# Two-layer graph network on one core: another order at the program's start and where the first pass hands over to the second

## The chip, the cores and the metric

The kernel runs on one core of a Trainium2 chip. The metric is the device time of one execution in microseconds. The core has five engines that run their own instruction streams and wait for one another by semaphores: TensorE (PE), VectorE (DVE), ScalarE (ACT), GpSimd (POOL) and SyncE (SP). DMAs are issued by SP, ACT or POOL.

## The reference

100,000 nodes with 128 features each (`x`), 25,000 edges (`src`, `dst`, sorted by `dst`, with 128 attributes each). Two layers, each in front of it a layer norm without weights and a relu, and each added to its input:

```python
h = relu(layernorm(x))                        # layer 0
m = relu([h[src], h[dst], edge_attr] @ msg_W1 + b) @ msg_W2 + b
agg = segment_sum(m, dst)
u = relu([h, agg] @ upd_W1 + b) @ upd_W2 + b
x = x + (layernorm(h + u) * gamma + beta)
h = relu(layernorm(x))                        # layer 1
m = relu([h[src], edge_attr] @ W1a + b) @ W1b + b
agg = segment_sum(m, dst) / max(count(dst), 1)
x = x + relu([h, agg, u_graph] @ W2a + b) @ W2b + b
```

Only nodes that are the `dst` of some edge have an `agg` other than zero.

## The kernel before

**Two passes.** The first pass goes over all nodes and computes both layers for each as if it had no edges, and goes over all edges and computes layer 0 properly for each edge's `dst` node. The rows of x after layer 0 go to a scratch in HBM (`x1_scratch`): the node rows in front, the edge rows behind. The second pass goes over the edges only, gathers the rows of `src` from the scratch (`src_row` says from which row), computes layer 1 for each edge's `dst` node, and scatters the rows over `out`. It may write a row only after the first pass has stored `out`, and may gather only after every row of the scratch is stored.

**Tiling.** A node group `p` has 1024 nodes in a tile of 128 x 1024 (98 groups, `NP`); an edge group `e` has 512 edges (49 groups, `EG`). All sums over equal `dst` are made along the edge list by a scan on DVE.

**First pass.** A loop over steps s = -4 ... 102 is written on each engine, and each engine has a list of pieces of different groups per step. Per node group: load x (SP, four buffers `n_x`), statistics of x (`stats`, `variances` on DVE, root on ACT, `invert` on DVE), `norm` on ACT to `n_xn` (eight activations), transposes to psT, relu to `n_hT`, product u in psU, relu `n_uT`, product d in psD, `hb` (POOL adds a bias row to `n_xn`), sum t = `n_xn` + psD on DVE, statistics of t, `affine` (16 instructions of DVE; N["zb"]) to `n_x1`, POOL's accumulating DMA adds x to it, store to the scratch by SP. Then layer 1 from statistics of x1 over transposes, products v1 (psV) and v0 (psU) with relus `n_v1T`, `n_v0T` on ACT, product o in psD, sum `n_out` on DVE, store by SP. Per edge group, spread over even and odd steps: two gathers of four tiles by POOL, norms, transposes to psU, product m, relu `a_mT`, scan to `a_sum`, product u, relu `a_uT`, product o in the lower half of psV, sum `a_t`, statistics, `affine` to `a_new`, POOL's sum with x, store.

The statistics of one step (36 columns: x, t, x1 of node groups, three kinds of an edge group) form a batch with one root and one `invert` (S["var"], S["sd"], S["norms"]).

**Lists.** At the start DVE derives index lists and counts: `lists_first` in step -2 (flags of equal neighbours, two scans of 49 x 512), `lists_second` and `lists_third` in step -1 (between them PE's `fold_first` and `fold_second`, small products; the last instruction of `lists_third` is a reciprocal of 49 x 512, `rcount`, used by the second pass), `bias_split` in step 0. Its results leave by SP's DMAs in steps 0 to 2.

**Second pass.** Another loop, over i = -4 ... 51, behind `first_phase_done` on every engine: it waits for all `out` sums, all `a_new` and all stores (lines 188 to 193). POOL issues four gathers for edge group i+3, an addition for i+1, four scatters for i-3. DVE: scan and product with the reciprocal counts (i-1), `invert` and eight normalisations (line 898) for i+1, statistics for i+2, sum `b_new` for i-2. PE: product m (W1as, psV), product u (W2as, psD), product z (W1bs, psU), transposes of the next group to psT, product d to psU. Its tiles `b_...` are halves of the rooms that the first pass used.

Names in the rows: `room` is any of the 27 tiles of 128 x 1024, `a_room` any of 17 of 128 x 512; `an_...` are statistics of the first pass, `bn_...` of the second. Line numbers that return: 672 statistics, 689 and 691 `invert`, 699 and 707 `affine`, 835 sum t, 819 `n_out`, 887 and 889 scan and product of the second pass, 916 `b_new`, 927 gather, 931 scatter, 941 `hb`, 1021 POOL's addition of the second pass.

## Time and profile before

| | us |
|---|---|
| runs (3) | 2334.18 to 2339.32, median 2338.78 |
| profiled execution, its own time | 2340.09 |
| its span in the trace | 2338.3 |
| mean granted clock of PE | 0.987 |
| busy: PE, DVE, POOL, ACT | 2209.0, 1950.4, 1877.9, 1607.0 |

The first pass lasts until about 1738 us, the second from there to 2333. A timeline gives the start of a group of like instructions, its duration, engine, line, operation, output and inputs, and in brackets how long the engine sat idle before it and what ended that. `x8` is the number of instructions; for PE a multiplication in f32 counts double. SPq rows are DMA issues. The matmul times are pipelined, so a row may begin a little before the one ahead ends.

### The profile page before, as it was taken

What the parts mean: (1) busy time and instruction counts of PE and PEld (TensorE: products, weight loads), DVE (VectorE), ACT (ScalarE), POOL (GpSimd) and SP (SyncE); (2) the same over time, 40 slices, a digit from 0 to 9 for tenths busy, and PEclk for the clock granted to TensorE, in tenths of its full rate; (3) what the DMA queues carried; (4) which work ended last, traced back from release to release, by engine and by line L of the source; (5) the groups of instructions that cost most, each with busy time, mean ns of one, the idle gap of its engine ahead of it and who ended that gap; (6) DMA issues with size and microseconds to landing.
All of it is one profiled execution on the core that took longest, in us unless ns stands there. A gap on an engine that the chain in (4) does not pass through costs nothing.

```text
span 2338.3 us, 38040 instructions
## 1 busy us (share of the span) xinstructions
PE 2209.0 (94%) x11138; PEld 1446.2 (62%) x11138; DVE 1950.4 (83%) x7314; ACT 1607.0 (69%) x3092; POOL 1877.9 (80%) x1527
## 2 busy tenths in 40 slices
PE   3899999999999999999999999999968999999997
PEld 2566666666666666666666666666644555555554
DVE  7899999999999999999999999999847677677663
ACT  3688888888888888888888888888833433334332
POOL 5788888888888888888888888888627888888876
PEclk8999999999999999999999999999989999999999
DMA  5546555564655556465555646555444444444441
GB/s 147 142 135 175 165 157 159 163 182 142 175 164 157 159 164 183 140 175 163 157 159 163 183 139 176 163 158 150 126 132 125 140 132 132 134 140 132 133 132 55
DMA packets 185564, 351.16 MB, mean 150 GB/s; under 512 B 37833, under 2 KB 90839, under 8 KB 185358
## 3 DMA queue, kind: packets, MB, share of 16 engines
q1 hardware_dynamic: 131150, 245.61, 31.2%
q0 software_dynamic: 51744, 101.48, 19.9%
q8 instruction: 90, 1.47, 0.3%
q10 hardware_dynamic: 2464, 1.64, 0.2%
q14 instruction: 116, 0.95, 0.2%
HBM read 220.91 MB, written 129.25 MB: 150 GB/s over the span
## 4 chain that ended last, share of the span: by engine, by line
PE 81%; POOL 9%; issue 5%; DVE 2%; ACT 1%; DMA 1%; POOLq 0%; SPq 0%; ACTq 0%; DVEq 0%
PE psD L353 17%; PE psU L331 16%; PE psV L331 16%; PE psT L326 8%; PE psD L344 8%; POOL out L931 4%; POOL room L927 4%; PE psD L331 3%; PE psD L350 3%; PE psU L326 2%; PE psV L451 2%; PE psU L344 2%; PE psV L452 2%; PE psV L344 2%; PE psV L450 1%
## 5 line engine op out<-in xcount | busy, mean ns | idle before, releaser
L531 ACT ACTIVATE room<-room,an_shift,an_rstd 128x128 f32<-128x128 f32 x1568 | 623.1, 483 | 10.1 <-DVE an_shift L691 7.0
L672 DVE BATCH_NORM_STATS2 an_stats<-room 128x6 f32<-128x128 f32 x2352 | 481.4, 277 | 9.3 <-DMA room<-x 5.9
L353 PE MATMUL psD<-W2bs,room 128*128 128x128 f32 x3136 | 402.1, 281 | 0.0
L353 PEld LDWEIGHTS psD<-W2bs,room 128*128 128x128 f32 x3136 | 364.8, 191 | 44.4 <-issue 44.4
L931 POOL DMA_INDIRECT row_map_scratch<-edge_row,rowidx x196 | 294.2, 1501 | 59.7 <-issue 59.7
L326 PEld LDWEIGHTS psT<-ident,room 128*128 128x128 f32 x1960 | 230.4, 142 | 172.0 <-issue 163.4
L927 POOL DMA_INDIRECT src_row<-row_map_scratch,srcc x196 | 286.4, 1461 | 59.7 <-issue 59.7
L326 PE MATMUL psT<-ident,room 128*128 128x128 f32 x1960 | 256.3, 274 | 45.7 <-ACT room L531 25.1
L941 POOL TENSOR_TENSOR room<-room,free_b 128x1024 f32<-128x1024 f32 x98 | 232.2, 2369 | 38.1 <-DVE room L707 23.0
L521 ACT ACTIVATE room<-psT 128x1024 f32<-128x1024 f32 (+1 forms) x294 | 251.3, 873 | 11.2 <-PE psT L326 11.2
L927 POOL DMA_INDIRECT room<-x_scratch,src_row x196 | 197.0, 1005 | 75.8 <-issue 57.0
L931 POOL DMA_INDIRECT out<-room,rowidx x196 | 205.1, 1046 | 61.8 <-issue 52.6
L927 POOL DMA_INDIRECT a_room<-x,dstc x196 | 193.0, 985 | 61.7 <-issue 55.4
L927 POOL DMA_INDIRECT a_room<-x,srcc x196 | 193.2, 986 | 59.3 <-issue 59.2
L835 DVE TENSOR_TENSOR room<-room,psD 128x1024 f32<-128x1024 f32 x98 | 119.6, 1221 | 120.7 <-PE psD L344 120.7
L699 DVE SCALAR_TENSOR_TENSOR room<-room,an_mean,free_b 128x128 f32<-128x128 f32 x784 | 215.9, 346 | 1.7
L707 DVE SCALAR_TENSOR_TENSOR room<-room,an_rstd,free_b 128x128 f32<-128x128 f32 x784 | 213.7, 343 | 0.0
L522 ACT ACTIVATE room<-psV,cols 128x512 f32<-128x512 f32 x98 | 62.0, 684 | 214.6 <-PE psV L331 214.6
L344 PEld LDWEIGHTS psD<-upd_W2s,room 128*128 128x128 f32 x1568 | 189.9, 195 | 26.3 <-issue 23.5
L331 PE MATMUL psU<-room,upd_W1s 128*128 128x512 f32 x392 | 188.4, 604 | 13.9 <-ACT room L521 13.9
L344 PE MATMUL psD<-upd_W2s,room 128*128 128x128 f32 x1568 | 194.2, 278 | 1.2 <-ACT room L522 1.2
L331 PE MATMUL psV<-room,W2as 128*128 128x512 f32 x392 | 185.2, 595 | 3.1 <-ACT room L521 2.2
(118 smaller groups left out, 3943.9 us busy)
## 6 DMA issues: line engine op xcount, KB each, us to landing
room<-x SPq DMA_DIRECT2D x98, 512.0 KB
room<-x POOLq DMA_DIRECT2D x98, 512.0 KB, 6.3
x_scratch<-room SPq DMA_DIRECT2D x98, 512.0 KB, 3.4
out<-room SPq DMA_DIRECT2D x98, 512.0 KB, 4.2
a_room<-edge_attr_T SPq DMA_DIRECT2D x49, 256.0 KB, 3.5
a_same<-same_scratch SPq DMA_DIRECT2D x49, 256.0 KB, 3.2
x_scratch<-a_room SPq DMA_DIRECT2D x49, 256.0 KB, 4.6
room<-x_scratch SPq DMA_DIRECT2D x49, 256.0 KB, 3.0
```

Source lines behind the costliest of these rows:

```text
L326: last = pe.transpose(tile(ps, j), tile(src, j), ident[:, :])
L331: last = pe.matmul(ps, weights[:, row, h * P:(h + 1) * P], part, start=(k == 0), stop=(k == len(parts) - 1))
L344: last = pe.matmul(tile(ps, j), tile(part, j), weights[:, h, :], start=(h == 0), stop=(h == len(parts) - 1))
L353: last = pe.matmul(tile(ps, j), tile(part, j), weights[:, h, :], start=False, stop=(h == len(parts) - 1 and j == first + TILES - 1))
L521: return act.activation(out_, in_, ACT.Relu)
L531: last = act.activation(tile(dst, j), tile(src, j), func, bias=an.shift[r][:, c:c + 1], scale=an.rstd[r][:, c:c + 1])
L672: last = dve.bn_stats(norms.stats[b % 2][:, first + j, :], tile(src, j))
L699: last = dve.scalar_tensor_tensor(out=tile(t, j), in0=tile(t, j), scalar=an.mean[r][:, c:c + 1], in1=gamma_b, op0=ALU.subtract, op1=ALU.mult)
L707: last = dve.scalar_tensor_tensor(out=tile(dst, j), in0=tile(t, j), scalar=an.rstd[r][:, c:c + 1], in1=beta_b, op0=ALU.mult, op1=ALU.add)
L927: pool.indirect_dma_start(out=dst, out_offset=None, in_=table, in_offset=bass.IndirectOffsetOnAxis(ap=idx, axis=0)).then_inc(semaphore, 16)
L931: pool.indirect_dma_start(out=table, in_=src, in_offset=None, out_offset=bass.IndirectOffsetOnAxis(ap=idx, axis=0), bounds_check=n_nodes - ...
L941: return pool.tensor_tensor(tiles(t), tiles(t), row.unsqueeze(1).broadcast_to([P, n, P]), ALU.add)
```

## The change

**Start.** SP sends the load of x(0) in front of the lists, x(1) behind them. ACT computes one root of one column (`first_root`) after its third DMA issue and issues the loads of W1as and W1bs in step -1 rather than at the start. DVE does `invert` of the first batch in front of `lists_first`, and the statistics of group 1 behind it. PE does the product u of group 0 in front of `fold_first`. ACT's roots of steps -2 and -1 come at the end of the step. POOL's `hb` of group 0 comes in step -1. `lists_third` moves to the end of DVE's step 0, `bias_split` to step 1, and SP's DMAs of their results one step later. The counts' maximum with 1 is written to a tile of its own (`row_rcount`), its reciprocal is made in four parts of 49 x 128 in steps 8 to 11, and stored in step 98.

**Hand-over.** `TAIL` is 98, `LAST` 48. The o-product of the last edge group moves from step 98 to step 97 and from psV to psT, its sum and statistics from steps 98 and 99 to step 98, its `affine` from step 100 to 99, POOL's sum and SP's store with it. `first_phase_done` is gone: POOL's gathers wait for the stores of the scratch alone, its first scatter for the stores of `out`. The first two rounds of the second pass on DVE and ACT and the transposes of edge group 0 on PE are written into steps 99 to 101, and SP's first loads into step 100. The tiles of the second pass are assigned to other rooms, so that none of them is in use by then.

```diff
+        rcount = row_room("_rcount")
...
-        b_xs, b_xd, b_xb, b_new = take_half(4), take_half(4), take_half(4), take_half(4)
-        b_xsn, b_xdn, b_attrT, b_sT, b_dT = take_half(2), take_half(2), take_half(2), take_half(2), take_half(2)
-        b_mT, b_uT = [take_half(2), take_half(2)], [take_half(2), take_half(2)]
-        b_zT, b_sum, b_agg, b_same, b_rcount = take_half(2), take_half(2), take_half(2), take_half(2), take_half(2)
...
+        b_xs, b_xd = halves_of(n_x[0:2]), halves_of(n_x[2:4])
+        b_xsn, b_xdn, b_attrT, b_sT = (halves_of([r]) for r in (n_xn[0], n_xn[1], n_t[0], n_t[1]))
+        b_dT, b_zT = halves_of([n_hT[0]]), halves_of([n_hT[1]])
+        b_mT = [halves_of([n_uT[h]]) for h in range(2)]
+        b_same, b_rcount, b_xb, b_sum, b_agg = map(whole, (a_xs, a_attrT, a_xd, a_xdn, a_sum))
+        b_uT = [halves_of([n_v0T[h]]) for h in range(2)]
+        b_new = halves_of(n_x1[0:2])
...
-        def first_phase_done(eng):
-            eng.wait_ge(N["out"], NP)
-            eng.wait_ge(A["new"], EG)
-            all_landed(eng, n_x1_stored, NP)
-            all_landed(eng, n_out_stored, NP)
-            all_landed(eng, a_stored, EG)
...
+            load_x(0)
             sp.dma_start(dstc[:, :, :], dst_cols).then_inc(lists_in, 16)
             sp.dma_start(srcc[:, :, :], src_cols).then_inc(lists_in, 16)
-            load_x(0)
             sp.dma_start(nextc[:, :, :], next_cols).then_inc(next_in, 16)
-            load_x(1)
             sp.dma_start(dstr, dst_rows).then_inc(rows_in, 16)
             sp.dma_start(prevr, prev_rows).then_inc(rows_in, 16)
+            load_x(1)
...
+                if s == NP:
+                    sp.wait_ge(L["rcount"], 1 + RCOUNT_PARTS)
                     sp.dma_start(rcount_d, rcount).then_inc(L["rcount_out"], 16)
...
+                if s == TAIL + 1:
+                    store_x1_edge(LAST - 1)
+                if s == TAIL + 2:
+                    store_x1_edge(LAST)
+                    sp.wait_ge(L["rcount_out"], 16)
+                    sp.wait_ge(N["xn"], NP)
+                    sp.wait_ge(N["zb"], NP)
+                    sp.wait_ge(A["xdn"], EG)
+                    sp.wait_ge(A["m_ps"], EG)
+                    for i in range(B_FIRST, 1):
+                        second_loads(i)
...
-                if s == -1:
-                    pe.wait_ge(node_w_in, 32)
-                    fold_first()
...
+                    if p == 0:
+                        pe.wait_ge(node_w_in, 32)
                     pair_product(psU, upd_W1s, 0, 0, n_hT[p % 2]).then_inc(N["u_ps"], 1)
+                if s == -1:
+                    fold_first()
...
+                    if s == TAIL - 1:
+                        rows_product(psT, [a_uT], upd_W2s, 0, TILES).then_inc(A["o_ps"], 1)
...
+                if s == TAIL + 1:
+                    pe.wait_ge(N["h1T"], NP)
+                    second(-1)
...
+            pe.wait_ge(N["v1T"], NP)
+            pe.wait_ge(N["v0T"], NP)
+            pe.wait_ge(N["out"], NP)
+            for i in range(0, B_END):
+                second(i)
...
+            act.wait_ge(const_ready, 1)
+            act.activation(first_root[:, :], eps[:, :], ACT.Sqrt, bias=eps[:, :], scale=1.0 / D)
...
+                if s in (-2, -1):
+                    root(s)
+                if s == TAIL + 1:
+                    second(-2)
+                if s == TAIL + 3:
+                    second(-1)
+                if s == -1:
+                    weights(W1as, W1a, second_w_in)
+                    weights(W1bs, W1b, second_w_in)
...
-                dve.tensor_scalar(count3, count2, 1.0, None, ALU.max).then_inc(L["rcount"], 1)
-                dve.wait_ge(L["rcount"], 1)
-                dve.reciprocal(rcount, count3).then_inc(L["rcount"], 1)
+                dve.tensor_scalar(rcount, count2, 1.0, None, ALU.max).then_inc(L["rcount"], 1)
...
+                if s == TAIL:
+                    scan(LAST)
...
+                if s == TAIL + 1:
+                    edge_affine(LAST)
+                    dve.wait_ge(n_x1_in[(NP - 1) % 4], landed(NP - 1, 4))
+                    last = stats(an, s, X1, PAIR_TILES, n_x1[(NP - 1) % 4])
+                    last.then_inc(S["stats"], 1)
+                    dve.wait_ge(S["stats"], s + 3)
+                    variances(an, s % 2, S["link"], s + 3).then_inc(S["var"], 1)
...
+                if s == TAIL:
+                    edge_sum(LAST, psT[:, 0:GROUP])
+                    dve.wait_ge(A["t"], EG)
+                    last = stats(an, s, ET, TILES, a_t)
...
+                if s == -2:
+                    lists_first()
+                    dve.wait_ge(n_x_in[1], landed(1, 4))
+                    last = stats(an, s + 1, X, PAIR_TILES, n_x[1])
...
+                if s == TAIL + 2:
+                    second(-2)
+                    second(-1)
+                if s == 0:
                     lists_third()
-                if s == 0:
+                if s == 1:
...
+                if edge(s - 8) and s - 8 < RCOUNT_PARTS:
+                    part = tile(rcount, s - 8)
+                    dve.wait_ge(L["rcount"], 1)
+                    dve.reciprocal(part, part).then_inc(L["rcount"], 1)
...
-            first_phase_done(pool)
-            pool.wait_ge(free_in, 16)
+            all_landed(pool, n_x1_stored, NP)
+            all_landed(pool, a_stored, EG)
+            pool.wait_ge(N["xn"], NP)
+            pool.wait_ge(A["xdn"], EG)
```

What stands in a row on the engines, at three places. DVE in step -2, before, from the last operation of the first batch's variances (line numbers of the kernel before; 689 and 691 are `invert`):

```order
L686 TENSOR_TENSOR an_sumsq<-an_sq,an_both 128x36
L712 MEMSET carries 1x50
L713 MEMSET room 49x512
L714 MEMSET room 49x512
L717 TENSOR_TENSOR samec<-dstc,nextc 128x196
L719 TENSOR_TENSOR room<-row_dst,row_prev 49x512
L721 SCALAR_TENSOR_TENSOR rowidx<-samec,dstc 128x196
L725 SCALAR_TENSOR_TENSOR room<-room 49x512
L726 SCALAR_TENSOR_TENSOR room<-room 49x512
L672 BN_STATS an_stats<-room 128x6 x8
L689 RECIPROCAL an_rstd<-an_sd 128x36
L691 SCALAR_TENSOR_TENSOR an_shift<-an_mean,an_rstd 128x36
```

DVE at the same place now (its lines 741 and 743 are `invert`, 724 the statistics):

```order
L738 TENSOR_TENSOR an_sumsq<-an_sq,an_both 128x36
L741 RECIPROCAL an_rstd<-an_sd 128x36
L743 SCALAR_TENSOR_TENSOR an_shift<-an_mean,an_rstd 128x36
L832 MEMSET carries 1x50
L833 MEMSET room 49x512
L834 MEMSET room 49x512
L837 TENSOR_TENSOR samec<-dstc,nextc 128x196
L839 TENSOR_TENSOR room<-row_dst,row_prev 49x512
L841 SCALAR_TENSOR_TENSOR rowidx<-samec,dstc 128x196
L845 SCALAR_TENSOR_TENSOR room<-room 49x512
L846 SCALAR_TENSOR_TENSOR room<-room 49x512
L724 BN_STATS an_stats<-room 128x6 x8
```

The first `invert` moved ahead of the eight list operations, and the statistics of group 1 stay behind them.

DVE in steps -1 and 0, before, from the end of `lists_third` (835 is the sum t of group 0):

```order
L755 CAST counts_hi<-room 49x512
L757 TENSOR_TENSOR counts_lo<-room,counts_hi 49x512
L758 TENSOR_SCALAR room<-room 49x512
L760 RECIPROCAL room<-room 49x512
L835 TENSOR_TENSOR room<-room,psD 128x1024
L672 BN_STATS an_stats<-room 128x6 x8
L678 TENSOR_TENSOR an_diff<-an_stats 128x36
L679 TENSOR_TENSOR an_both<-an_stats 128x36
```

DVE in steps 0 and 1 now, from the same operation (751 and 759 are `affine` of group 0, 954 the sum t of group 1):

```order
L875 CAST counts_hi<-room 49x512
L877 TENSOR_TENSOR counts_lo<-room,counts_hi 49x512
L878 TENSOR_SCALAR row_rcount<-room 49x512
L751 SCALAR_TENSOR_TENSOR room<-room,an_mean,free_b 128x128 x8
L759 SCALAR_TENSOR_TENSOR room<-room,an_rstd,free_b 128x128 x8
L724 BN_STATS an_stats<-a_room 128x6 x8
L954 TENSOR_TENSOR room<-room,psD 128x1024
```

The reciprocal is gone from here, the sum t of group 0 and its statistics moved ahead of `lists_third`, and `affine` follows the lists directly.

PE at the hand-over, before, from the transposes of the last node group's x1 (psT) to the first products of the second pass (W1as, W1bs):

```order
L326 MATMUL psT<-ident,room 128x128 x8
L331 MATMUL psV<-room,W2as 128x512 x2
L331 MATMUL psU<-room,W2as 128x512 x2
L350 MATMUL psD<-bias_rows,ones 128x512
L353 MATMUL psD<-W2bs,room 128x128 x8
L350 MATMUL psD<-bias_rows,ones 128x512
L353 MATMUL psD<-W2bs,room 128x128 x8
L326 MATMUL psT<-ident,room 128x128 x8
L331 MATMUL psV<-room,W1as 128x512 x4
L331 MATMUL psU<-room,W1bs 128x512 x2
```

PE now, at the same place (line 347 transposes, 352 products, 371 and 374 the o-product in psD):

```order
L347 MATMUL psT<-ident,room 128x128 x8
L352 MATMUL psV<-room,W2as 128x512 x2
L352 MATMUL psU<-room,W2as 128x512 x2
L347 MATMUL psT<-ident,room 128x128 x8
L371 MATMUL psD<-bias_rows,ones 128x512
L374 MATMUL psD<-W2bs,room 128x128 x8
L371 MATMUL psD<-bias_rows,ones 128x512
L374 MATMUL psD<-W2bs,room 128x128 x8
L352 MATMUL psV<-room,W1as 128x512 x4
L352 MATMUL psU<-room,W1bs 128x512 x2
```

The transposes of edge group 0 moved ahead of the o-product of the last node group.

## Rows read from the trace of the kernel before

**Rows 1.** Stretches: us, busy per engine (instructions), granted clock, DMA share, GB/s.

```profile
0.00:100.00 100.00, 52.95 (x227) 35.14 (x228) 73.39 (x280) 47.27 (x96) 65.01 (x61) 0.86 0.48 137
120.00:1680.00 1560.00, 1526.08 (x8372) 1045.73 (x8370) 1440.03 (x5569) 1294.75 (x2513) 1320.76 (x1003) 1.00 0.56 161
```

**Rows 2.** Timeline of PE, second pass: start, us, instructions, [idle before <-releaser].

```profile
1770.47 3.70 PE L331 MATMUL psV<-room,W1as 128*128 128x512 f32 x8 [0.39 <-ACT room L521]
...
1793.07 3.60 PE L331 MATMUL psV<-room,W1as 128*128 128x512 f32 x8
```

**Rows 3.** Waits after 1787: who waited, for whom, us in total, times, longest.

```profile
POOL room L1021 <- DVE room L916: 4.0, 1, 4.0
```

**Rows 4.** POOL by line, 1790 to 2290: busy us, mean ns, idle before.

```profile
L931 POOL DMA_INDIRECT out<-room,rowidx x170 | 178.8, 1052 | 46.0 <-issue 45.7 <-DVE room L916 0.3
```

**Rows 5.** Timeline of DVE, start of the program.

```profile
15.73 0.35 DVE L689 RECIPROCAL an_rstd<-an_sd 128x36 f32<-128x36 f32 x1
...
17.39 1.65 DVE L672 BATCH_NORM_STATS2 an_stats<-a_room 128x6 f32<-128x128 f32 x8 [1.08 <-DMA a_room<-x,srcc]
...
22.51 0.29 DVE L730 COPY msg_W2T<-psV 128x128 f32<-128x128 f32 x1 [2.74 <-PE psV L363]
...
30.42 0.29 DVE L740 COPY msg_upd_W<-psV 128x128 f32<-128x128 f32 x1 [4.15 <-PE psV L375]
...
34.42 3.35 DVE L760 RECIPROCAL room<-room 49x512 f32<-49x512 f32 x1
...
43.23 0.41 DVE L766 CAST bias_parts<-bias_rest 1x512 bf16<-1x512 f32 x1
...
45.09 2.17 DVE L699 SCALAR_TENSOR_TENSOR room<-room,an_mean,free_b 128x128 f32<-128x128 f32 x8
...
52.15 1.22 DVE L835 TENSOR_TENSOR room<-room,psD 128x1024 f32<-128x1024 f32 x1 [1.23 <-PE psD L344]
...
57.88 2.22 DVE L699 SCALAR_TENSOR_TENSOR room<-room,an_mean,free_b 128x128 f32<-128x128 f32 x8
```

**Rows 6.** Chain that ended last, first 110 us: start, us, what.

```profile
1.66 5.67 DMA room<-x
```

**Rows 7.** DMA issues of the first 12 us: KB each, us to landing.

```profile
srcc<-src_cols SPq DMA_DIRECT2D x1, 98.0 KB, 2.6
```

**Rows 8.** Timeline of POOL, start.

```profile
49.45 2.36 POOL L941 TENSOR_TENSOR room<-room,free_b 128x1024 f32<-128x1024 f32 x1 [15.31 <-DVE room L707]
```

**Rows 9.** Timeline of DVE in the full periods, step 8.

```profile
174.56 1.22 DVE L835 TENSOR_TENSOR room<-room,psD 128x1024 f32<-128x1024 f32 x1 [1.08 <-PE psD L344]
```

**Rows 10.** Timeline of DVE, hand-over of the passes.

```profile
1709.94 0.38 DVE L689 RECIPROCAL an_rstd<-an_sd 128x36 f32<-128x36 f32 x1 [2.99 <-ACT an_sd L574]
...
1722.14 1.14 DVE L699 SCALAR_TENSOR_TENSOR a_t<-a_t,an_mean,free_b 128x128 f32<-128x128 f32 x4
...
1752.25 1.64 DVE L672 BATCH_NORM_STATS2 bn_stats<-room 128x6 f32<-128x128 f32 x8 [13.98 <-DMA room<-x_scratch,src_row]
...
1755.27 3.82 DVE L898 TENSOR_SCALAR room<-room,bn_mean,bn_rstd 128x128 f32<-128x128 f32 x8
...
1773.37 2.16 DVE L898 TENSOR_SCALAR room<-room,bn_mean,bn_rstd 128x128 f32<-128x128 f32 x8
```

**Rows 11.** Timeline of SP's issues, hand-over.

```profile
1738.67 0.43 SPq L295 DMA_DIRECT2D x_scratch<-a_room  x1
```

**Rows 12.** Timeline of POOL, hand-over.

```profile
1742.81 1.05 POOL L927 DMA_INDIRECT room<-x_scratch,src_row  x1 [16.94 <-DMA x_scratch<-a_room]
```

**Rows 13.** Timeline of PE, hand-over.

```profile
1729.78 1.88 PE L331 MATMUL psU<-room,W2as 128*128 128x512 f32 x4
...
1735.48 2.05 PE L353 MATMUL psD<-W2bs,room 128*128 128x128 f32 x16
...
1760.06 5.81 PE L331 MATMUL psV<-room,W1as 128*128 128x512 f32 x8
```

**Rows 14.** The page's groups by line, whole program.

```profile
L931 POOL DMA_INDIRECT row_map_scratch<-edge_row,rowidx x196 | 294.2, 1501 | 59.7 <-issue 59.7
```

More of the change, by code:

```diff
@@ L709, in affine, with scan @@
                 last.then_inc(zb, 1)
+            def scan(e):
+                dve.wait_ge(a_same_in, landed(e))
+                dve.wait_ge(A["mT"], e + 1)
+                before = 0.0
+                if edge(e - 1):
+                    dve.wait_ge(A["sum"], e - 1 + 1)
+                    before = a_sum[(e - 1) % 2][:, GROUP - 1:GROUP]
+                if edge(e - 2):
+                    dve.wait_ge(A["u_ps"], e - 2 + 1)
+                dve.tensor_tensor_scan(a_sum[e % 2][:, :], a_same[:, :], a_mT[:, :], before, ALU.mult, ALU.add
+                                       ).then_inc(A["sum"], 1)
@@ new lines, in _, with second @@
+            d_ps = psU[:, GROUP:PAIR]
+            def second(i):
+                g = i - 1
+                if edge(g):
+                    r = g % 2
+                    dve.wait_ge(b_same_in[r], landed(g, 2, 2))
+                    dve.wait_ge(B["zT"], g + 1)
+                    before = 0.0
+                    if edge(g - 1):
+                        dve.wait_ge(B["sum"], g - 1 + 1)
+                        before = b_sum[1 - r][:, GROUP - 1:GROUP]
+                    dve.tensor_tensor_scan(b_sum[r], b_same[r], b_zT[r], before, ALU.mult, ALU.add).then_inc(B["sum"], 1)
+                    dve.wait_ge(B["sum"], g + 1)
+                    dve.tensor_tensor(b_agg[r], b_sum[r], b_rcount[r], ALU.mult).then_inc(B["agg"], 1)
+                g = i + 1
+                if edge(g):
+                    dve.wait_ge(B["sd"], g + 1)
+                    r = g % 2
+                    invert(bn, r, B["link"], g + 1).then_inc(B["norms"], 1)
+                    for first, dst, src, done in ((0, b_xsn[r], b_xs[g % 4], B["xsn"]), (TILES, b_xdn[r], b_xd[g % 4], B["xdn"])):
+                        for j in range(TILES):
+                            c = first + j
+                            last = dve.tensor_scalar(tile(dst, j), tile(src, j), bn.mean[r][:, c:c + 1],
+                                                     bn.rstd[r][:, c:c + 1], ALU.subtract, ALU.mult)
+                        last.then_inc(done, 1)
+                g = i + 2
+                if edge(g):
+                    r = g % 2
+                    dve.wait_ge(b_src_in[g % 4], landed(g, 4, TILES))
+                    stats(bn, r, 0, TILES, b_xs[g % 4])
+                    dve.wait_ge(b_xd_in[g % 4], landed(g, 4))
+                    stats(bn, r, TILES, TILES, b_xd[g % 4]).then_inc(B["stats"], 1)
+                    dve.wait_ge(B["stats"], g + 1)
+                    variances(bn, r, B["link"], g + 1).then_inc(B["var"], 1)
+                g = i - 2
+                if edge(g):
+                    dve.wait_ge(B["o_ps"], g + 1)
+                    dve.wait_ge(B["xb"], g + 1)
+                    if edge(g - 4):
+                        dve.wait_ge(b_scattered[g % 4], landed(g - 4, 4, TILES))
+                    dve.tensor_tensor(b_new[g % 4], d_ps, b_xb[g % 4], ALU.add).then_inc(B["new"], 1)
@@ L919, in _ @@
+                if edge(s - 8) and s - 8 < RCOUNT_PARTS:
+                    part = tile(rcount, s - 8)
+                    dve.wait_ge(L["rcount"], 1)
+                    dve.reciprocal(part, part).then_inc(L["rcount"], 1)
+            for i in range(0, B_END):
+                second(i)
         @block.gpsimd
```

487 lines of the change are left out of this document (228 added, 259 removed).

## Prediction

> **What bounds the kernel now.** I read the table of stretches first [rows 1]. From 120 to 1680 us PE is busy 1526 of 1560 us at full clock, so nothing is to be had there without less work. In the first 100 us it is busy 53 us, at a mean clock of 0.86. Then I read the two places where the order changes: DVE, POOL and SP over the first 60 us, and DVE, SP, POOL and PE where the first pass hands over to the second, each row with the wait in front of it.
>
> The second pass has two bounds close together. PE needs 22.6 us for two steps (1770.47 to 1793.07 [rows 2]), 11.3 a step. POOL waits for a finished group once, 4.0 us, early [rows 3]; after that it issues back to back, 170 scatters in 500 us [rows 4], four a step, so 11.8 us a step. The end therefore hangs on when POOL resumes after that one wait, which is for the first `b_new`, and that hangs on PE's first steps. The two move together.
>
> **The profiled execution** took 2340.09 us (span 2338.3); the median of the three runs is 2338.78. I work in times of the trace and take the sum from both.
>
> **Start of the program.** DVE is the thread to follow. It takes the statistics of the first gathered rows at 17.39 and reaches the first `affine` at 45.09 [rows 5]: 27.7 us. In the changed order this stretch loses four things: the reciprocal of 49x512, 3.35 us; `bias_split`, 43.23 to 45.09, 1.86 us, which comes one step later; the wait for PE's `fold_first`, 2.74 us; and the wait for `fold_second`, 4.15 us [rows 5].
>
> The two waits go because group 0 runs ahead. x(0) is the first load; it took 5.67 us from its issue at 1.66 [rows 6], and takes dstc's place in SP's queue now, two issues or 0.9 us sooner, so it is there by 6.5 at the latest. Its `invert` came at 15.73, behind the list work and the statistics of group 1, which now stand behind it. Eight statistics take 1.65 us, I allow 1.5 for variances and root (the table of ScalarE is loaded by then), so `invert` starts near 9.6. From `invert` to the result of `fold_first` it was 22.51 - 15.73 = 6.8 us; the product u(0), now in front of it, adds 1.9 us, twice that on a slow clock (half of the 3.7 us of eight [rows 2]). PE is done by 20.2 and DVE asks at 21.0. `fold_second` follows about 4 us later, and DVE asks for it at 30. What is left is 27.7 - 3.35 - 1.86 - 2.74 - 4.15 = 15.6 us.
>
> What is added: dstc and srcc stand behind x(0) on SP's queue now, and all gathers wait for them. srcc landed 2.6 us after its issue [rows 7], one place ahead of x(0)'s and so near 1.2: at 3.8. Sent one place, 0.45 us, later it lands 0.45 us later if x(0) beside it costs nothing, and 2.7 us later if it must wait until x(0) is through at 6.5. I take 1.3, between the ends, since the small lists need little of their own. First `affine`: 17.39 + 1.3 + 15.6 = 34.3, against 45.09, 10.8 us earlier.
>
> The Trainium skill (DMA: Bandwidth & Descriptors, section Queues, rings and completion order) says that a DMA engine takes one issuer's descriptors in the order of its ring. By that rule the lists wait for x(0), and the delay would be 2.7 us; by the row of srcc alone 0.45.
>
> The next step: `affine` takes 4.3 us, to 38.6. POOL's addition `hb` of 2.36 us [rows 8] must follow, as POOL waits for `zb`; the sum t(1) comes at 41.0, against 52.15 [rows 5]. PE's d(1), which ended DVE's wait there, is no later: it came 14.4 us after the sum t(0) (52.15 less 34.42 + 3.35), and t(0) now stands in front of `lists_third` (4.0 us) and 5.5 us of its own step, so at 24.8, d(1) at 39.2. From t(1) to the next `affine` it was 5.73 us, now 1.86 more for `bias_split`: 48.6 against 57.88, **9.3 us gained**. From there the order of the work is the old one. Bounds: lists 0.45 late give 10.2, 2.7 late 7.9, and a microsecond more for `fold_first` 7.
>
> What hides the moved pieces: each quarter of the reciprocal is 3.35/4 = 0.84 us, in four steps in which DVE waits 1.08 us for PE [rows 9]; without that cover it would be 3.4 us. The bias rows are wanted in step 3 only. The loads of W1as and W1bs are issued by ScalarE in step -1, where it waits for DVE, and wanted 1700 us later. The one-column root is off the path.
>
> **Change of the passes.** Before, the last edge group's `affine` starts at 1722.14, its store is issued at 1738.67 behind two stores of `out`, the first gather at 1742.81, its data is read at 1752.25, and PE's first product starts at 1760.06 [rows 10 to 13]. In the changed order the edge group's o-product stands in step 97, in front of v0(95) on PE, and its sum and statistics (1.5 us of DVE) belong to batch 98. DVE waited 2.99 us for the root of batch 98, until 1709.94, and the root stood behind v0(95); so the new DVE work fits into that wait, and the root is later by the 1 us of the product alone. `invert` 1710.9, `affine` 1711.5 to 1713.8, POOL's addition (half of the 2.36, and a little) to 1715.1. The store goes out at once. From that store to the first gather it was 4.14 us, landing included: first gather at **1719.3, 23.5 us earlier**. From gather to data it was 9.44 us: 1728.7. DVE has just finished out(96) then and waits about 1 us.
>
> Then 3.0 us to L898, and L898 itself 3.82 us [rows 10]: 1735.6. PE is done with v0(97) near 1732.4 (1731.7 before [rows 13], 0.7 later by the product put in front) and waits at the transposes of edge group 0, though o(97) could run. This is the wait that the change adds: o(97), 4.6 us (two halves of 2.05 and their bias rows), stands behind it, and `out(97)` and the first product behind that. Last transpose 1736.2, o(97) to 1740.8, sum 0.7: first product at 1741.5, 18.5 us before 1760.06. That product took 5.81 us, after 20 us almost without work, and the same work takes 3.60 later [rows 2, 13]; PE now idles only about 4 us in front, most of it ahead of o(97), so I take 3.6. At the second such product (1770.47) the gain is 18.5 + 2.2 = **20.8 us**. ScalarE's new wait, the root of edge group 0 in front of v1T(97), ends near 1731.5, and v0T(97) is out by 1734, before PE wants it. Bounds: L898 at the 2.16 us of 1773.37 and data as soon as DVE is free give 23.5; a product of 5.8 us again gives 18.5.
>
> The Trainium skill (SBUF — State Buffer, section Who interferes with whom) says that DVE in a two-port mode and GpSimd keep each other out. POOL issues gathers beside both rows of L898, at 3.82 and at 2.16 us, so the trace bears it out in part. By the rule the 3.82 stands; without it 1.6 us more are gained.
>
> POOL resumes with the first `b_new`, whose distance to the second product is the old one; the 28 gathers it has to issue up to there start 23.5 us earlier, so they are in time. The last steps of the program are untouched. **Sum: 9.3 + 20.8 = 30.1 us**: 2310.0 for the profiled execution, 2308.7 for the median. The bounds, 7 + 18.5 and 10.2 + 23.5, give 2305.1 to 2313.3.
>
> **Rivals.**
> (a) PE's new wait decides. Every microsecond by which the first gathered group comes after 1728.7 is lost whole, since o(97) and all behind it stand there. For it: SP sends 1 MB of loads right behind the last store, so the gathers meet a full queue. Against: so they did when the 9.44 us were measured. With 8 us lost: 2317.
> (b) The start gives nothing: the gathers are held up so long (9 us more) that DVE is where it was; 20.8 us remain, 2318. Against it: that is over three times the upper bound of 2.7 us.
> (c) The change doesn't do what it says at the hand-over: a store that the gathers wait for comes as late as before, and only the start counts, 2329.5. Against: all that these stores need is ready 20 us before the old gathers.
> (d) Slower. POOL's stream of the second pass has 392 issues at 1052 ns; issues of its kind in the first pass took 1501 ns [rows 14]. The buffers of the second pass lie in other rooms now. If that lengthens an issue by more than 30.1/392 = 0.077 us, the kernel is slower; at 1501 ns by 176 - 30 = 146 us. Against: the work of DVE and POOL beside each other is the same in this loop, and little of it overlaps the first pass.
>
> **How the numbers follow.** The forecast 0.80, (a) 0.09, (b) 0.04, (c) 0.03, (d) 0.02, something that hides both gains 0.02. All but the last two are faster by over 0.2% (4.7 us, about what a measurement of this kernel can tell): faster 0.96, same 0.02, slower 0.02. The range takes in the bounds, rivals (a) and (b), and 3 us below the bounds for gaps of PE in steps 2 and 3 that an earlier start may close too: 2302 to 2318.
>
> **What would show it.** Right: DVE's first `affine` near 34 and the second near 49; the first gather of the second pass near 1710 (1719.3 less the start's gain); a wait of PE of 3 to 4 us in front of the transposes of group 0; the span after the second product as long as before (568 us). Wrong: statistics of the first gathered rows later than 20; DVE idle in front of the copies from psV; a mean of the second pass's issues above 1.1 us.

## The result, and the profile after

| | before | changed |
|---|---|---|
| median, us | 2338.99 (2334.18 to 2342.22, 6 runs) | 2323.87 (2321.57 to 2325.47, 6 runs) |
| profiled execution, us | 2340.09, span 2338.3 | 2324.64, span 2322.8 |

The ratio is 0.9936, 95% interval 0.9923 to 0.9949: 15.1 us faster, where 30.1 were forecast, and outside the range of 2302 to 2318. The start of the sum t(p) on DVE in each step (before less after) and the second product of edge groups in the second pass cut the 15.5 us between the two spans into four parts:

| stretch | us gained |
|---|---|
| start, to the sum of step 8 (174.56, now 165.63) | 8.9 |
| steps 8 to 14 (sum of step 14: 276.82, now 280.92) | -13.0 |
| steps 14 to 97 (sum of step 97: 1690.32, now 1694.72) | -0.3 |
| hand-over, to the second product (1770.47, now 1758.20) | 16.7 |
| from there to the end | 3.2 |

First the stretches, against [rows 1]; columns as there.

```profile
0.00:100.00 100.00, 65.84 (x266) 42.94 (x267) 77.14 (x305) 54.24 (x109) 79.00 (x66) 0.86 0.53 146
120.00:1680.00 1560.00, 1517.22 (x8307) 1040.72 (x8306) 1431.57 (x5522) 1284.90 (x2494) 1324.78 (x995) 1.00 0.56 160
```

PE does 13 us more in the first 100 us, and 9 us less from 120 to 1680: the stretch that I had called full got holes.

**Start.** DVE's timeline of the changed kernel, against [rows 5] (start, us, instruction, idle before it and its releaser):

```profile
18.78 1.65 DVE L724 BATCH_NORM_STATS2 an_stats<-a_room 128x6 f32<-128x128 f32 x8 [3.49 <-DMA a_room<-x,srcc]
21.46 0.28 DVE L850 COPY msg_W2T<-psV 128x128 f32<-128x128 f32 x1
33.62 2.17 DVE L751 SCALAR_TENSOR_TENSOR room<-room,an_mean,free_b 128x128 f32<-128x128 f32 x8
41.23 1.22 DVE L954 TENSOR_TENSOR room<-room,psD 128x1024 f32<-128x1024 f32 x1 [1.78 <-POOL room L1026]
48.99 2.17 DVE L751 SCALAR_TENSOR_TENSOR room<-room,an_mean,free_b 128x128 f32<-128x128 f32 x8
```

The copy from psV at 21.46 has no wait any more; the first `affine` is at 33.62, the second at 48.99.

**Steps 8 to 14.** DVE's sums in steps 8 to 13 of the changed kernel; in [rows 9] the wait in front of step 8's is 1.08 us, for PE.

```profile
165.63 1.22 DVE L954 TENSOR_TENSOR room<-room,psD 128x1024 f32<-128x1024 f32 x1 [1.05 <-PE psD L365]
182.83 1.22 DVE L954 TENSOR_TENSOR room<-room,psD 128x1024 f32<-128x1024 f32 x1 [1.63 <-POOL room L1026]
205.00 1.22 DVE L954 TENSOR_TENSOR room<-room,psD 128x1024 f32<-128x1024 f32 x1 [4.59 <-POOL room L1026]
222.53 1.22 DVE L954 TENSOR_TENSOR room<-room,psD 128x1024 f32<-128x1024 f32 x1 [1.97 <-PE psD L365]
244.69 1.22 DVE L954 TENSOR_TENSOR room<-room,psD 128x1024 f32<-128x1024 f32 x1 [4.56 <-POOL room L1026]
262.83 1.22 DVE L954 TENSOR_TENSOR room<-room,psD 128x1024 f32<-128x1024 f32 x1 [3.28 <-PE psD L365]
```

Three times DVE waits for L1026, POOL's `hb`. In steps 11 and 13 it waits for PE, 0.8 and 2.1 us longer than in the kernel before (1.19 both times). PE itself had stood idle for 3.03 us ahead of each, and its granted clock was 0.50, the lower of its two levels, from 217.9 to 221.3 and from 255.4 to 262.3. The second time:

```profile
257.80 1.94 PE L347 MATMUL psU<-ident,a_room 128*128 128x128 f32 x8 [3.03 <-issue]
259.54 3.26 PE L365 MATMUL psD<-upd_W2s,room 128*128 128x128 f32 x16
```

So about 2.9 of the 13 us are lost by way of PE, as a consequence of the late `hb`: in e1 below, where `hb` is in time, the clock is 1.00 from 160 to 285 us. The step with the longest wait, on DVE (L997 is the quarter of the reciprocal):

```profile
189.22 0.93 DVE L997 RECIPROCAL row_rcount<-row_rcount 49x128 f32<-49x128 f32 x1
190.08 2.08 DVE L751 SCALAR_TENSOR_TENSOR room<-room,an_mean,free_b 128x128 f32<-128x128 f32 x8
192.09 2.18 DVE L759 SCALAR_TENSOR_TENSOR room<-room,an_rstd,free_b 128x128 f32<-128x128 f32 x8
194.19 1.27 DVE L772 TENSOR_TENSOR_SCAN a_room<-a_same,a_room 128x512 f32<-128x512 f32 x1
195.38 1.11 DVE L751 SCALAR_TENSOR_TENSOR a_t<-a_t,an_mean,free_b 128x128 f32<-128x128 f32 x4
```

and on POOL, first the changed kernel, then the same step before:

```profile
190.32 6.99 POOL L1012 DMA_INDIRECT a_room<-x,dstc  x1 [0.30 <-issue]
197.62 1.02 POOL L1016 DMA_INDIRECT row_map_scratch<-edge_row,rowidx  x1 [0.30 <-issue]
...
202.53 2.37 POOL L1026 TENSOR_TENSOR room<-room,free_b 128x1024 f32<-128x1024 f32 x1
```

```profile
197.18 0.95 POOL L927 DMA_INDIRECT a_room<-x,dstc  x1 [0.30 <-issue]
198.44 1.01 POOL L931 DMA_INDIRECT row_map_scratch<-edge_row,rowidx  x1 [0.30 <-issue]
199.75 3.69 POOL L931 DMA_INDIRECT row_map_scratch<-edge_row,rowidx  x1 [0.30 <-issue]
...
206.00 2.37 POOL L941 TENSOR_TENSOR room<-room,free_b 128x1024 f32<-128x1024 f32 x1
```

Most issues take about a microsecond. One in each step takes longer, by turns 2.56 and 3.69 us before, and it always lies beside DVE's `affine` and scan. Lying there is not enough, though: up to 1690 us the kernel before has 780 indirect issues, of which 94 took over 1.3 us, all of them beside a `scalar_tensor_tensor` or a scan of DVE; but 235 others lay beside such work for more than four fifths of their time and took 1.16 us or less, as the one at 198.44. What picks the issue that is held stays open. `affine` began at 197.10 before, and the issue caught was the third from there; now the issue at 190.32 is caught at once and takes 6.99 us. In steps 8 to 11 of the changed kernel the long issues take 4.69, 6.99, 4.50 and 7.37 us. From the start of `affine` to the sum it was 208.66 - 197.10 = 11.6 us, and now it is 205.00 - 190.08 = 14.9.

**Hand-over.** DVE, POOL and PE, against [rows 10, 12, 13]:

```profile
1715.87 1.14 DVE L751 SCALAR_TENSOR_TENSOR a_t<-a_t,an_mean,free_b 128x128 f32<-128x128 f32 x4
1733.99 1.64 DVE L724 BATCH_NORM_STATS2 bn_stats<-room 128x6 f32<-128x128 f32 x8 [2.00 <-DMA room<-x_scratch,src_row]
1736.94 3.72 DVE L811 TENSOR_SCALAR room<-room,bn_mean,bn_rstd 128x128 f32<-128x128 f32 x8
```

```profile
1722.91 1.05 POOL L1012 DMA_INDIRECT room<-x_scratch,src_row  x1 [3.38 <-issue]
```

```profile
1739.78 0.66 PE L347 MATMUL psT<-ident,room 128*128 128x128 f32 x4 [2.83 <-DVE room L811]
...
1742.29 3.78 PE L374 MATMUL psD<-W2bs,room 128*128 128x128 f32 x16
...
1746.54 2.29 PE L374 MATMUL psD<-W2bs,room 128*128 128x128 f32 x16
1749.92 3.67 PE L352 MATMUL psV<-room,W1as 128*128 128x512 f32 x8 [1.09 <-DVE room L934]
...
1758.20 3.70 PE L352 MATMUL psV<-room,W1as 128*128 128x512 f32 x8 [0.39 <-ACT room L556]
```

PE waits 2.83 us at the transposes, and o(97) behind them, which takes 2.05 us for a half at full clock, takes 3.78 and 2.29: the granted clock is 0.50 from 1742 to 1746, the lower of the two levels, 1.2 GHz against 2.4.

### The profile page after: what moved, and what is told of

Read it like the earlier page. It is cut to its first block, busy times and chain, and to the rows that moved or that the text cites. A ratio compares the mean times of both kernels' runs of the same rounds, so it can differ in the third digit from the quotient of the medians.

```text
span 2322.8 us, 38024 instructions
## 1 busy us (share of the span) xinstructions
PE 2216.5 (95%) x11138; PEld 1451.1 (62%) x11138; DVE 1943.0 (84%) x7317; ACT 1607.7 (69%) x3093; POOL 1900.0 (82%) x1527
## 4 chain that ended last, share of the span: by engine, by line
PE 75%; POOL 12%; issue 6%; DVE 3%; ACT 1%; DMA 1%; POOLq 0%; ACTq 0%; DVEq 0%
PE psD L374 15%; PE psV L352 15%; PE psU L352 15%; PE psT L347 8%; PE psD L365 7%; POOL out L1016 4%; POOL room L1012 4%; PE psD L352 3%; PE psD L371 2%; PE psU L347 2%; PE psV L513 2%; PE psU L365 2%; PE psV L514 2%; PE psV L365 2%; POOL a_room L1012 1%
## 5 line engine op out<-in xcount | busy, mean ns | idle before, releaser
L1012 POOL DMA_INDIRECT a_room<-x,dstc x196 | 208.5, 1064 | 63.7 <-issue 55.7
L1012 POOL DMA_INDIRECT room<-x_scratch,src_row x196 | 196.5, 1002 | 66.9 <-issue 60.7
L1026 POOL TENSOR_TENSOR room<-room,free_b 128x1024 f32<-128x1024 f32 x98 | 232.3, 2371 | 18.8 <-issue 9.6
```

The lines of the kernel that those rows point to most:

```text
L1012: pool.indirect_dma_start(out=dst, out_offset=None, in_=table, in_offset=bass.IndirectOffsetOnAxis(ap=idx, axis=0)).then_inc(semaphore, 16)
L1026: return pool.tensor_tensor(tiles(t), tiles(t), row.unsqueeze(1).broadcast_to([P, n, P]), ALU.add)
```

## The experiments

Each run is the changed kernel with one edit, unless it says otherwise. "Lost" is the change of (sum before less sum here) from step 8 to step 14.

| run | median, us | ratio to before (95%) | lost, us |
|---|---|---|---|
| changed kernel | 2323.87 | 0.9936 (0.9923 to 0.9949) | 13.0 |
| e1 quarters in front of the sum | 2311.18 | 0.9886 (0.9870 to 0.9903) | 0.0 |
| e2 no quarters | 2311.92 | 0.9891 (0.9875 to 0.9908) | 0.0 |
| e3 kernel before, with quarters | 2352.14 | 1.0053 (1.0035 to 1.0072) | 11.8 |
| e4 no scatters in steps 8 to 11 | 2313.54 | 0.9898 (0.9881 to 0.9914) | 0.4 |
| e5 o(97) first | 2318.92 | 0.9924 (0.9907 to 0.9940) | 12.4 |
| e6 e1 and e5 | 2306.46 | 0.9874 (0.9858 to 0.9891) | 0.0 |
| e7 quarters in steps 60 to 63 | 2323.52 | 0.9947 (0.9930 to 0.9963) | 0.0; 11.3 from step 60 to 66 |
| e8 pauses in `affine` | 2318.48 | 0.9926 (0.9909 to 0.9942) | 6.1 |
| e9 eight narrow parts | 2328.41 | 0.9961 (0.9947 to 0.9975) | 12.9 from step 8 to 16 |
| e10 e6, reciprocal whole at the start | 2311.86 | 0.9893 (0.9877 to 0.9910) | 0.0 |
| e11 e6, map two steps later | 2310.18 | 0.9886 (0.9869 to 0.9902) | 0.0 |
| e12 e11, last map gathers earlier | 2305.21 | 0.9862 (0.9846 to 0.9879) | 0.0 |

My theory for the loss was the place of the quarter (A). The rivals were DVE's time as such (B) and an early start that cannot be kept (C).

**e1.** The quarter moves to where DVE waits.

```diff
+                if edge(s - 8) and s - 8 < RCOUNT_PARTS:
+                    part = tile(rcount, s - 8)
+                    dve.wait_ge(L["rcount"], 1)
+                    dve.reciprocal(part, part).then_inc(L["rcount"], 1)
                 p = s
                 if pair(p):
                     dve.wait_ge(N["d_ps"], p + 1)
...
-                if edge(s - 8) and s - 8 < RCOUNT_PARTS:
-                    part = tile(rcount, s - 8)
-                    dve.wait_ge(L["rcount"], 1)
-                    dve.reciprocal(part, part).then_inc(L["rcount"], 1)
```

> The changed kernel with one edit: in steps 8 to 11 each quarter of the reciprocal (49x128) stands directly in front of the sum t(p), where DVE waits 1.05 us for PE, instead of at the end of the step, in front of the next affine.
> Theory A (place: the quarter pushes affine, 4.3 us of DVE work on two SBUF inputs, onto POOL's indirect DMA issues, one of which then takes 4.5 to 7.4 us instead of 2.56 to 3.69, so that POOL's hb and with it the sum come late): here affine stays where it was, the long issues stay at 2.6 to 3.7 us, and the 13.1 us between the sums of steps 8 and 14 come back up to what 0.94 us exceeds the wait by: 2310 to 2314 us. Theory B (DVE's own time: any 0.94 us more of DVE work in a step costs the loop 3.3 us, wherever it stands): as the changed kernel, 2324. Theory C (the early start is given back between steps 8 and 14 whatever DVE does there): 2324.

2311.18 us; the loss is gone whole, and B and C with it. DVE's timeline, step 9:

```profile
181.27 0.93 DVE L953 RECIPROCAL row_rcount<-row_rcount 49x128 f32<-49x128 f32 x1
182.55 1.22 DVE L958 TENSOR_TENSOR room<-room,psD 128x1024 f32<-128x1024 f32 x1 [0.35 <-PE psD L365]
```

The same 0.93 us now come out of the wait, of which 0.35 is left, and the next long issue, at 191.96, takes 3.42 us. The cover of 1.08 us was there, and here the quarter stands right under it.

**e2.**

```diff
-        RCOUNT_PARTS = TILES
+        RCOUNT_PARTS = 0
```

> The changed kernel without the four quarters of the reciprocal: the counts are stored as they are, so the mean of the second pass is not formed; all else is the same work. Theories A and B: the 13.1 us lost between steps 8 and 14 come back whole, 2324 - 13 = 2311 us, and the distance from the sum of step 8 to that of step 97 is that of the kernel before (1515.8 us). Theory C: 2324, the loss stands where it stood.

This kernel leaves out the division by the counts in the second layer. 2311.92 us, no loss: the same as e1, where the quarters are done. A quarter in its own wait is free.

**e3.** The kernel before, with this behind `bias_split`, `spare` being a row of ones:

```diff
+                if 8 <= s < 8 + TILES:
+                    part = tile(spare, s - 8)
+                    dve.wait_ge(L["spare"], 1)
+                    dve.reciprocal(part, part)
```

> The kernel before, with its whole reciprocal where it was, and four reciprocals of 49x128 more at the end of steps 8 to 11, on a row of ones that nobody reads. Start and hand-over are those of before. Theory A: one POOL issue a step grows from 2.56 to 3.69 us to over 4 us, hb comes late, and about 13 us are lost between steps 8 and 14: 2352 us; 2342 if the phase of POOL against DVE in this kernel spares half of it. Theory B: 13 us, 2352. Theory C: within 0.2 per cent of before, 2339 to 2340.

2352.14 us, 14.3 above before. The quarters alone, with nothing else of the change, lose 11.8 us between steps 8 and 14, nearly the 13.0 that they lose in it. The same issue is caught, and the sum of step 10 waits for `hb` (L947 here):

```profile
199.78 6.99 POOL L933 DMA_INDIRECT a_room<-x,dstc  x1 [0.31 <-issue]
```

```profile
214.42 1.22 DVE L837 TENSOR_TENSOR room<-room,psD 128x1024 f32<-128x1024 f32 x1 [4.54 <-POOL room L947]
```

**e4.** At the map's scatters:

```diff
-                    for j in range(TILES):
+                    for j in range(0 if 8 <= g < 12 else TILES):
                         scatter(row_map, rowidx[:, g, j:j + 1], edge_row[:, g, j:j + 1], map_set[g % 4])
```

> The changed kernel with the quarters where they are, but POOL leaves out the 16 map scatters of edge groups 8 to 11 (row_map from edge_row, the issues in which it was caught in steps 8 and 10), so it reaches hb 4 to 8 us sooner in steps 8 to 11; the map misses these groups. Theory A: the DMA issues of the gathers may still be held for some us, but hb is no longer late, and most of the 13.1 us come back: 2311 to 2314. Theory B: the quarters cost what they did, 2324. A third way (the long issues hold DVE too, both lose): 2316 to 2320.

This kernel leaves four edge groups out of the map. 2313.54 us, 0.4 lost. The quarters stand in front of `affine` as in the changed kernel, but POOL has four issues less and no issue above 1.1 us in these steps. So the way from the quarter to the loss goes through POOL. Whether the four issues' own time (some 5 us a step, an estimate from 1.3 us for an issue and its gap) or the end of the long ones gave `hb` its room, this run does not tell apart. The sum of step 10, with the quarter of 0.94 us at 188.24:

```profile
200.10 1.22 DVE L954 TENSOR_TENSOR room<-room,psD 128x1024 f32<-128x1024 f32 x1 [0.65 <-PE psD L365]
```

The wait for PE is 0.65 us where it was 1.05 before: with POOL out of the way the wait does cover most of a quarter, also from the end of the step ahead. So the forecast's cover was real, and what it lacked was POOL.

**e7.**

```diff
-                if edge(s - 8) and s - 8 < RCOUNT_PARTS:
-                    part = tile(rcount, s - 8)
+                if edge(s - 60) and s - 60 < RCOUNT_PARTS:
+                    part = tile(rcount, s - 60)
```

> The changed kernel with the four quarters at the end of steps 60 to 63 instead of 8 to 11, where POOL's four last issues of a step are gathers of the map instead of scatters and its long issues took 1.5 to 4.2 us. Theory A (place in the step): the loss moves with them, 8 to 14 us between the sums of steps 60 and 66, 2319 to 2325 us, and none between steps 8 and 14. If what counts is that steps 8 to 11 come soon after the start: no loss, 2311.

2323.52 us. The loss moves with them (8.15 us ahead of before at step 60, 3.14 behind at step 66), with the same picture on POOL:

```profile
1075.92 7.14 POOL L1012 DMA_INDIRECT a_room<-x,dstc  x1 [0.30 <-issue]
```

**e8.** A `bn_stats` behind each group of eight of `affine`, in the steps that the quarters push.

```diff
+            def pause(j):
+                dve.wait_ge(ident_ready, 2)
+                dve.bn_stats(spare[:, 6 * j:6 * j + 6], ident[:, :])
```

> The changed kernel with the quarters where they are, and two more DVE instructions in each affine of steps 9 to 12 (a bn_stats of 128x128, one input in SBUF, 0.2 us) between its two groups of eight and behind them. Theory P (POOL's issue is held because affine runs on two inputs in SBUF without a break; an instruction of one input lets it through): the issues of 4.5 to 7.4 us shrink to 2.6 to 3 us and, although DVE has 1.6 us more to do, the loss falls from 13 us to under 6: 2311 to 2317 us. If the long issues come from something else (the DMA rings, or the table in HBM): they stay, the loss is 13 us and up to 2 more: 2324 to 2327.

DVE has more to do, and the loss falls from 13.0 to 6.1 us. The long issues of 4.69 and 6.99 us split in two:

```profile
171.08 2.06 POOL L1025 DMA_INDIRECT row_map_scratch<-edge_row,rowidx  x1 [0.30 <-issue]
173.44 2.50 POOL L1025 DMA_INDIRECT row_map_scratch<-edge_row,rowidx  x1 [0.30 <-issue]
...
187.21 2.14 POOL L1021 DMA_INDIRECT a_room<-x,dstc  x1 [0.30 <-issue]
189.66 5.00 POOL L1025 DMA_INDIRECT row_map_scratch<-edge_row,rowidx  x1 [0.30 <-issue]
```

```profile
188.98 0.28 DVE L749 BATCH_NORM_STATS2 spare<-ident 128x6 f32<-128x128 f32 x1
```

The issue at 187.21 ended at 189.35, just behind the first pause (188.98 to 189.26). The one after it ran past the second pause, 5.00 us. A break helps, not every time; loss and issues are between what the two theories expected, and the loss is just above the "under 6" of P. The median, 2318.48, is 1.5 us above the range of P although this program's start happened to be 2 us better than the changed kernel's.

**e9.**

```diff
-        RCOUNT_PARTS = TILES
+        RCOUNT_PARTS = 2 * TILES
...
-                    part = tile(rcount, s - 8)
+                    part = rcount[:, 64 * (s - 8):64 * (s - 7)]
```

> The changed kernel with the reciprocal in eight parts of 49x64 at the end of steps 8 to 15, in front of the next affine, instead of four of 49x128. DVE's work per step grows by about half of 0.94 us. Theory A with a threshold (a push of half a microsecond leaves the POOL issue where affine meets it as before, 2.6 to 3.7 us): no loss, 2311 to 2313. Theory A without one (any push is paid, in proportion): the same 13 us, now over steps 8 to 17, 2324; anything between says how steep it is.

2328.41 us, no better than four: each part costs 1.6 us instead of 3.3, for twice as many steps, so half the push costs half, and no threshold lies between the two. Another 1.5 us are lost between steps 16 and 97 (1.2 in e3 and e8), whose cause stays open.

**e5, e6.** The hand-over. On PE:

```diff
-                if s == TAIL + 1:
-                    pe.wait_ge(N["h1T"], NP)
+                if s == TAIL + 2:
                     second(-1)
```

> The changed kernel with one edit on PE: the transposes of edge group 0 of the second pass stand behind the product o(97) instead of in front of it. Theory H (the hand-over missed its forecast because o(97) stood behind a wait of 2.83 us and then ran at the slow clock, 3.78 + 2.29 us instead of 2 x 2.05): o(97) starts near 1738.6, when v0T(97) is out, and is over by 1743.3; the transposes are over by 1744.5, ScalarE's copy of them by 1745.2, first product near 1745.5 instead of 1749.9: 2324 - 4 = 2320 us (2318 to 2322). Rival (the product gives back what o(97) gains, since PE waits right in front of it now and it runs at the slow clock, 5.8 us as before the change): 2322 to 2324.

2318.92 us against 2323.87. PE's timeline:

```profile
1737.98 0.39 PE L371 MATMUL psD<-bias_rows,ones 3*128 3x512 bf16 x1 [1.21 <-ACT room L556]
1738.30 2.05 PE L374 MATMUL psD<-W2bs,room 128*128 128x128 f32 x16
...
1742.48 1.04 PE L347 MATMUL psT<-ident,room 128*128 128x128 f32 x8
1743.97 3.67 PE L352 MATMUL psV<-room,W1as 128*128 128x512 f32 x8 [0.45 <-ACT room L555]
```

The wait is 1.21 us instead of 2.83, o(97) runs at full clock (0.50 there before, 1.00 now), and the first product starts 5.9 us sooner. It doesn't slow down either, so the rival falls.

> The edit of PE's order (transposes behind o(97)) and the quarters of the reciprocal in front of the sum t(p), together. If the two gains are independent: 2311 less what the edit of PE's order gains alone, by theory H 2307 us (2305 to 2309), by its rival 2309 to 2311.

2306.46 us: the two edits add up (12.7 and 5.0 us alone, 17.4 together).

**e10, e11, e12** stand on top of e6. e10, in `lists_third`, with the quarters taken out:

```diff
+                dve.wait_ge(L["rcount"], 1)
+                dve.reciprocal(rcount, rcount).then_inc(L["rcount"], 1)
```

> The kernel with both edits (quarters gone from the steps, PE's transposes behind o(97)), but with the whole reciprocal of 49x512 (3.35 us) in lists_third again, at step 0 in front of bias_split. What it costs is what the move out of the start was worth by itself. My term in the forecast (3.35 us of DVE on the start's path): 2306.5 + 3.4 = 2310. Rival (DVE waits 5.8 us for PE two steps later, so the start hides it): 2306.5 to 2307.5.

2311.86, 5.4 us more than e6 (3.3 us by the spans, 4.4 us at the sum of step 8): the start does not hide the reciprocal, and taking it out was worth 3.3 to 5.4 us, for which the term was 3.35.

e11, on POOL:

```diff
-            SET_SLOT, GET_SLOT = 0, EG
+            SET_SLOT, GET_SLOT = 2, EG + 2
```

> The kernel with both edits, and the map's scatters and gathers on POOL begin two steps later (group g in step g + 2, its gather in step g + 51). In the changed kernel the scatters of steps 0 and 1 met the first two affines: issues of 3.61 and 6.45 us at 35.14 and 48.78, and the sum of step 1 waited 1.78 us for hb. At the hand-over POOL idles 7.7 us in front of the last edge group's sum, so the eight issues moved there cost nothing. Theory A: 1 to 3 us less than 2306.5, 2303.5 to 2305.5. Rival (the start waits for PE, 5.8 us in step 2, and the gathers now meet the affines instead): 2306 to 2308.

2310.18, a miss. The start is 1.5 us better, but the first gather of the second pass waits for the last map gather to land, a wait that I had priced at nothing:

```profile
1714.22 0.94 POOL L1011 DMA_INDIRECT room<-x_scratch,src_row  x1 [5.23 <-DMA src_row<-row_map_scratch,srcc]
```

e12, on top of e11:

```diff
-                g = s - GET_SLOT
-                if edge(g):
...
+                for g in [s - GET_SLOT] * (s < TAIL + 1) + [LAST] * (s == TAIL - 1):
+                    if edge(g):
```

> As the kernel with both edits and the map two steps later, but the map's last four gathers stand in step 97, where POOL waits 5.7 us, instead of step 99, in front of the first gather of the second pass. In the run before this one the start was 1.5 us better than with both edits alone (sum of step 8 at 163.46 against 164.98), and the first gather waited 5.23 us for the landing of the last map gathers. If that wait was the whole loss: first gather at 1707.5 us, 1.5 us less than both edits alone, 2305 us. If the late start of the map costs elsewhere too: 2307 or more.

2305.21 (2304.90 to 2307.54). The wait is gone; the first gather is at 1709.01 as in e6 (1709.06), not at 1707.5, since the last 1.5 us of e11's start did not come back (sum of step 8 at 164.89, e6 164.98). e12 and e6 cannot be told apart by these runs. Both beat the kernel before and the changed one, by 1.3 to 1.4% and by 0.7 to 0.8%.

## Why the prediction missed

**The step that failed** is "each quarter of the reciprocal is 3.35/4 = 0.84 us, in four steps in which DVE waits 1.08 us for PE [rows 9]; without that cover it would be 3.4 us." The quarter takes 0.93 us and the wait was there, but the quarter stands at the end of the step, ahead of `affine`, and the wait ahead of the sum. In between, `affine` was pushed by 0.9 us against POOL's issues, for which the step had no term: `hb` came late, and DVE waited up to 4.59 us for it. The cost was 13 us, 3.3 us for each quarter, where I had allowed 3.4 us for all four as the bound. e1 to e4 and e7 show the place as the cause, and POOL as the way.

Without that step the forecast was close: e1, where the quarters cost nothing, took 2311.18 us against 2308.7. Some of that is luck: in e1 the start gave 8.0 us (9.3 forecast) and the hand-over 18.2 (20.8), and 2.9 us that the forecast did not have came at the very end of the program (see below).

The page [rows 14] already held the sign: L931's mean was 1501 ns where the same kind of issue took 1052 in the second pass [rows 4]. I used it for rival (d) and did not ask which issues were long, nor beside what.

That it is a port of SBUF was not shown; the runs show that POOL's issues are long beside `affine` and scan, and that one held issue ended with a one-input instruction put between. The Trainium skill (SBUF — State Buffer, section Who interferes with whom) says that an instruction of DVE with two inputs in SBUF contends with a GpSimd instruction that reads SBUF, and that a DMA which a DVE instruction seems to stall was one whose descriptors GpSimd makes. The trace agrees in part: 6.99 us for one issue beside five such groups, but 1.01 us for the issue at 198.44 in the kernel before, which lay beside `affine` too. I had weighed that section at L898 only, where it decided 1.6 us, and not here, where it decided 13. The section infers that `tensor_tensor`, whose second input comes the same way, leaves descriptor generation alone; for `scalar_tensor_tensor` and the scan, which have two inputs too, these traces show issues several times as long beside them.

**Start: right to 0.4 us, in part by two misses that cancel.** First `affine` 33.62 (forecast 34.3), sum t(1) 41.23 (41.0), second `affine` 48.99 (48.6), gain 8.9 us (9.3). The first `affine` was 0.7 us early, but from there to t(1) it was 7.6 us and not 6.7, since a POOL issue of 3.61 us at 35.14 held up `hb`; in e6, which has no such issue there, it was 6.8. x(0)'s statistics began at 4.80, sooner than the bound of 6.5. The lists' delay was 18.78 - 17.39 = 1.4 us (1.3 taken). The Trainium skill's rule on the order of a ring (DMA: Bandwidth & Descriptors, section Queues, rings and completion order) would have made it 2.7, by the forecast's estimate. The trace lies between the two ends.

**Hand-over: mechanism right, 16.7 us where 20.8 were forecast.** All times of the forecast are 4.4 us later, by the state at step 97. `affine` of the last edge group: 1711.5 + 4.4 = 1715.9, measured 1715.87. First gather: 1723.7, measured 1722.91. Statistics of its data: 1733.1, measured 1733.99. The data was 0.9 us late although the gather was 0.8 early: 11.1 us from gather to data instead of 9.44. L811 took 3.72 us there, beside POOL's gathers, so the 3.82 of the forecast stood; at 1751.40, where POOL was idle for 1.5 us of it, it took 2.13. The mis-sized term is "o(97), 4.6 us": from 1741.76 to 1748.83 it took 7.1, since the wait in front of it brought the slow clock, which I had priced for the product alone. Those 2.5 us and the late data are most of the 4.1 that are missing. So rival (a) had the right place, with 0.9 us by late data and 2.5 by the clock. e5 gives the 2.5 us back and shortens the wait as well: its hand-over gains 22.5 us.

**End.** 568 us were forecast from the second product to the end, 564.6 measured, 3.2 us better, and the forecast had no term for it. The gain at the second product, 12.3 us, is still 12.3 at the 36th of the 49 edge groups and 11.1 at the 47th; at the 48th it is 15.5. Just ahead of that one the kernel before had a wait of PE and the slow clock behind it (0.50 from 2293.6 to 2297.0), and the changed kernel had neither:

```profile
2293.99 3.47 PE L344 MATMUL psU<-W2bs,room 128*128 128x128 f32 x16 [2.99 <-DVE room L916]
```

The change altered no order there, and why that wait went is not shown.

Rivals (b), (c) and (d) did not happen: the gathers of the second pass took 1002 ns, its scatters 1053.

## What to carry to other kernels

A wait surely covers work that stands directly in front of it. Work put elsewhere in the same step first moves everything up to the wait, and is covered only if nothing on the way meets another engine: from the same place four quarters cost 13 us with POOL's issues beside them and 0.4 us without (e4). When the issues of GpSimd's DMAs have a mean well above their usual microsecond, list the long ones with what DVE does beside them, before anything on DVE is moved. On PE, put the product that can run ahead of the one that must wait.

## What was not expected of the hardware

- One indirect DMA issue on GpSimd took up to 7.37 us beside DVE's `affine` and scan, against 0.95 to 1.1 us for its neighbours in the same step.
- What a piece of DVE work costs is set by its place: 0.93 us of DVE work in front of `affine` cost 3.3 us of the program, half of it cost 1.6 (e9), and the same 0.93 us in front of the sum cost nothing.
- PE kept its clock over waits of 1.21 us (e5, granted clock 1.00). After 2.83 us at the hand-over, and after 3.03 us ahead of the sums of steps 11 and 13, it fell (changed kernel, granted clock 0.50).
- The start differs between programs with the same order of work in it. Where POOL had an issue of 3.61 us in step 1, at 35.14 in the changed kernel, the sum of step 1 came at 41.2 to 41.4; where it had none (e6, e8) at 39.4 to 39.9. By step 8 the gain was 8.0 to 10.9 us.
